# Chain 1's travelling rows carried by Pool instead of VectorE, with another lead of the masks

## The chip, the cores and the metric

The kernel runs on one core of a Trainium2 chip. The metric is the device time of one execution in microseconds. Three runs of the kernel before took 698.29, 698.85 and 702.14 us; the median is 698.85.

A core has five engines that run their own instruction queues in order and wait for each other by semaphores: TensorE (PE in the profile), VectorE (DVE), ScalarE (ACT), Pool (POOL, also GpSimd) and SyncE (SP, which here only issues loads and stores).

## What is computed

`adj` is an 8192 x 8192 matrix of zeros and ones (about 32 ones in a row, and the diagonal), `x` is 8192 x 64. For each row, the ones are ranked from left to right, the last 100 of them get weights that halve with each step away from the last, and the weighted rows of `x @ weight` are summed. Then bias and `x` are added and each row is normalized:

```python
support = input @ weight
mask = (adj != 0).astype(support.dtype)
rank = jnp.cumsum(mask, axis=1)
deg = rank[:, -1:]
k = jnp.minimum(deg, 100.0)
pos = rank - (deg - k)
w = mask * jnp.where(pos > 0, 0.5 ** (k - pos), 0.0)
out = w @ support + bias
# then layernorm(x + out) over the 64 columns
```

## The kernel before

The matrix is read transposed and from its last column on: a weight depends only on how many ones stand behind it, so the count can travel in that direction and the weights need no second look. The 8192 rows are split into two **chains** of 4096, worked on in turn; each chain has four **slabs** of 1024 rows. Within a slab the 8192 columns come in 64 blocks of 128, two at a time: 32 **pairs** of a slab, 128 steps of the whole kernel (`STEPS`), each step with both chains. The two blocks of a pair are called HI and LO.

One step of one chain goes through all engines. SyncE loads the adj blocks (two pairs of one chain at a time, 2 MB) into a ring of four tiles. VectorE compares each block with zero (lines 492 and 494, `compare`) and writes a 128 x 1024 `mask`; the ring's place is free again after that, and SyncE's next load waits for it. TensorE counts the ones behind each place by matmuls with triangular constants (`count_pair`, lines 713 and 717). ScalarE turns counts into weights by writing bits of a power of two (`weigh`, lines 447 and 449). TensorE adds up weights times support (line 745).

The **travelling rows** tie one pair to the next. After the LO block of pair i-1 is weighed, the last partition of its weights holds the count so far. `carry` (lines 503 to 512) subtracts the weights of pair i-1 from the mask of pair i on partitions 96 to 127 (`WINDOW`; only the last of them matters, the instruction takes 32): 32 x 1024 elements of two bytes. At a slab's first pair it subtracts a constant instead (line 508). TensorE's count of a pair's LO block waits for it (`carried`), in one queue for both chains; ScalarE's weights follow, and then the next carry. Before the change VectorE carries both chains.

Pool makes constants at the start, then, for each step, saves the carried rows of both chains with a small DMA (line 413, `save_row`), which waits for `carried` of both. Four times, at steps 8 to 11, it adds the bias to a slab of `x` (line 421, 128 x 1024 in fp32), and in each slab from the second on it takes an inverse square root for the norm (`invert`, line 397).

VectorE's order is written out by hand. In step i it carries chain 0, makes part of the wanted masks, carries chain 1, and makes the rest. How many masks are wanted is set by `compared_by`: those of all pairs up to a lead that `AHEAD` gives, at most `MOST` = 3 compares of a chain in one step. At the start of a slab the norm of the slab before stands in the same queue (`add_x`, `take_turned`, `square`, `find_var`, `scale`).

Of the kernel before, what the change touches and what calls it, by code (L numbers as in the profile page):

```python
def bass_decayed_graph_layernorm(nc, x_columns, adj_blocks, weight, bias, out):
# [23 lines left out]
    ALU = mybir.AluOpType  # L25
# [5 lines left out]
    GROUPS, BLOCKS, ROWS = adj_blocks.shape[1], adj_blocks.shape[3], adj_blocks.shape[4]  # L31
    CHAINS = 2
    CS = range(CHAINS)
    SLABS = N // (ROWS * CHAINS)
    PAIRS = N // P // 2
    STEPS = SLABS * PAIRS
# [3 lines left out]
    HI, LO, OVER = 0, 1, 2  # L40

    UNITS = 4
    MASKS = 7


    AHEAD = ((0, 4), (100, 3), (108, 2), (116, 1))
    SINGLE = 8
    TWO = 2
    MOST = 3
    WINDOW = slice(96, 128)  # L50
    X_LOAD, X_MASK = 20, 28
    WTS = 6
    TAKE = (2, 3)
    NORM_FIRST, NORM_AT = (4, 9), (0, 1, 4)
# [24 lines left out]
    BIAS_FIRST = 8  # L79
# [6 lines left out]
    with ExitStack() as ctx:  # L86
        def sb(name, shape, dt):
            return ctx.enter_context(nc.sbuf_tensor(name, shape, dt))
# [4 lines left out]
        def sem(name):  # L93
            return ctx.enter_context(nc.semaphore(name))

        adj_ring = [sb(f"adj_ring{r}", [P, BLOCKS, ROWS], fp32) for r in range(UNITS)]
        mask = [sb(f"mask{i}", [P, 2, CHAINS, ROWS], bf16) for i in range(MASKS)]
        left = sb("left", [P, ROWS], bf16)
        rows = [sb(f"rows{i}", [P, ROWS], bf16) for i in range(2)]
        wts = [[sb(f"wts{c}_{i}", [P, ROWS], bf16) for i in range(WTS)] for c in CS]  # L100
# [17 lines left out]
        start = sb("start", [P, 1], fp32)  # L118
# [50 lines left out]
        tables_made = sem("tables_made")  # L169
# [7 lines left out]
        x_biased = sem("x_biased")  # L177
# [14 lines left out]
        mask_ready = [sem(f"mask_ready{c}") for c in CS]  # L192
        left_ready = sem("left_ready")
        carried = [sem(f"carried{c}") for c in CS]
# [3 lines left out]
        wts_ready = [sem(f"wts_ready{c}") for c in CS]  # L198
# [5 lines left out]
        inverted = [sem(f"inverted{c}") for c in CS]  # L204
# [6 lines left out]
        def number(b, i):  # L211
            return 2 * i + (b == HI)
# [23 lines left out]


        def compared_by(i):
            j = min(STEPS, i + [ahead for first, ahead in AHEAD if i >= first][-1]) - 1
            return max(masks_made.index((j, c)) for c in CS) + 1  # L240

        places = [sum(pairs for _, _, pairs in units[:u]) for u in range(len(units))]

        def place(u):
# [63 lines left out]
        def _(pool):  # L310
# [84 lines left out]
            def invert(slab, c):  # L395
                pool.wait_ge(norm_steps[c], after_turn(slab, VAR))
                pool.tensor_tensor(inv[c][:, :], var[c][:, :], minus_half[:, :], ALU.pow)\  # L397
                    .then_inc(inverted[c], 1)

            def store(slab, c):  # L400
                pool.wait_ge(norm_steps[c], slab * NORM + SCALED)
                pool.dma_start(out[c * SLABS + slab, :, :, :], y[c][:, :, :])\
                    .then_inc(stored[c], 16)

            def save_row(i):
                slab, n = divmod(i, PAIRS)
                if n == 0 and slab >= 2:
                    pool.wait_ge(left_counted, slab - 1)
                if i == 0:
                    pool.wait_ge(rows_cleared, 2)  # L410
                for c in CS:
                    pool.wait_ge(carried[c], i + 1)
                pool.dma_start(rows[slab % 2][CHAINS * n:CHAINS * (n + 1), :],  # L413
                               mask[i % MASKS][P - 1:P, HI, :, :]).then_inc(row_saved[i % MASKS], 16)

            def add_bias(slab):
                pool.wait_ge(sup_summed, PREPS)
                pool.wait_ge(scale_steps, 1)
                pool.wait_ge(bias_loaded, 32)
                of = x_cols[:, slab * ROWS:(slab + 1) * ROWS]  # L420
                pool.tensor_tensor(of, of, bias_sb[:, :].broadcast_to([P, ROWS]), ALU.add).then_inc(x_biased, 1)

            for i in range(STEPS):
                slab, n = divmod(i, PAIRS)
                save_row(i)
                if 0 <= i - BIAS_FIRST < SLABS:
                    add_bias(i - BIAS_FIRST)
                for c in CS:
                    if slab > 0 and n == NORM_FIRST[c] + 2:
                        invert(slab - 1, c)  # L430
                    if slab > 0 and n == NORM_FIRST[c] + 5:
                        store(slab - 1, c)
# [49 lines left out]
        def _(dve):  # L482
# [19 lines left out]

            def carry(i, c):

                of = mask[i % MASKS][WINDOW, HI, c, :]
                dve.wait_ge(mask_ready[c], i + 1)
                if i % PAIRS == 0:
                    dve.tensor_scalar(of, of, start[WINDOW, 0:1], None, ALU.subtract).then_inc(carried[c], 1)
                else:
                    e = number(LO, i - 1)  # L510
                    dve.wait_ge(wts_ready[c], e + 1)
                    dve.tensor_tensor(of, of, wts[c][e % WTS][WINDOW, :], ALU.subtract).then_inc(carried[c], 1)  # L512
# [130 lines left out]
            for c in CS:  # L643
                carry(0, c)
# [6 lines left out]
            for c in CS:  # L651
                carry(1, c)
# [8 lines left out]
            for i in range(3, STEPS):  # L661
                slab, n = divmod(i, PAIRS)
                wanted = min(done + MOST, compared_by(min(i + 1, STEPS - 1)))
                first, second = (1, 0) if slab > 0 and n == TAKE[0] else (0, 1)
# [196 lines left out]
```

## Time and profile before

| | |
|---|---|
| median of the runs | 698.85 us |
| profiled execution | 698.2 us |
| its span, first to last instruction | 696.4 us |
| busy: TensorE, VectorE, ScalarE, Pool | 609.4, 570.5, 530.5, 149.5 us |
| adj, x and the rest read | 272.66 MB, 395 GB/s over the span |
| mean granted TensorE clock | 0.992 |

Busy time counts an engine's instructions on data, not its waiting. The slices of the DMA's rate show how full the memory path is, the groups how long one instruction of a kind takes and what its engine waited for, and the timeline which instructions of two engines stand beside each other. Start to start of neighbours in the timeline tells what one instruction costs its engine, which can be less than its duration where two overlap.

### The profile page before, as it was taken

What the parts mean: (1) busy time and instruction counts of PE and PEld (TensorE: products, weight loads), DVE (VectorE), ACT (ScalarE), POOL (GpSimd) and SP (SyncE); (2) the same over time, 40 slices, a digit from 0 to 9 for tenths busy, and PEclk for the clock granted to TensorE, in tenths of its full rate; (3) what the DMA queues carried; (4) which work ended last, traced back from release to release, by engine and by line L of the source; (5) the groups of instructions that cost most, each with busy time, mean ns of one, the idle gap of its engine ahead of it and who ended that gap; (6) DMA issues with size and microseconds to landing.
All of it is one profiled execution on the core that took longest, in us unless ns stands there. A gap on an engine that the chain in (4) does not pass through costs nothing.

```text
span 696.4 us, 8576 instructions
## 1 busy us (share of the span) xinstructions
PE 609.4 (88%) x2794; PEld 262.7 (38%) x2794; DVE 570.5 (82%) x849; ACT 530.5 (76%) x529; POOL 149.5 (21%) x198
## 2 busy tenths in 40 slices
PE   3797579789899998789888999978888999999995
PEld 3342224233335433333334443323333544444443
DVE  3997997787889898677888899767888788988983
ACT  0876469678786887678787798858778689999993
POOL 5011232112111232111111133211111133212121
PEclk9999999999999999999999999999999999999998
DMA  8999999999999999999999999999999989999960
GB/s 320 432 425 426 427 425 373 407 426 423 426 426 425 428 422 426 364 427 427 422 428 420 398 404 426 372 404 428 424 426 424 373 336 404 392 375 418 419 267 32
DMA packets 26268, 275.86 MB, mean 396 GB/s; under 512 B 7024, under 2 KB 7024, under 8 KB 8432
## 3 DMA queue, kind: packets, MB, share of 16 engines
q1 hardware_dynamic: 21408, 273.18, 95.1%
q0 software_dynamic: 4576, 2.11, 1.1%
q8 instruction: 23, 0.38, 0.2%
q14 instruction: 21, 0.17, 0.1%
q10 hardware_dynamic: 240, 0.02, 0.0%
HBM read 272.66 MB, written 2.10 MB: 395 GB/s over the span
## 4 chain that ended last, share of the span: by engine, by line
DMA 39%; PE 35%; DVE 19%; issue 5%; ACT 1%; DVEq 1%; POOLq 0%; POOL 0%; SPq 0%
DMA adj_ring<-in_adj_blocks 37%; PE acc L745 14%; PE count L717 13%; DVE mask L494 7%; PE count L713 6%; DVE mask L512 6%; DVE mask L492 4%; DMA x_cols<-in_x_columns 1%; PE acc L759 1%; PE count L795 1%; DVE sums L595 1%; DVE support L579 1%; ACT wts L449 1%; DVEq L491 0%; DVE y L603 0%
## 5 line engine op out<-in xcount | busy, mean ns | idle before, releaser
L449 ACT ACTIVATE wts<-count,shift 128x1024 uint16<-128x1024 f32 x256 | 281.3, 1114 | 128.0 <-PE count L717 128.0
L745 PE MATMUL acc<-wts,support 128*128 128x512 bf16 x1024 | 300.7, 380 | 0.8 <-DVE y L603 0.6
L447 ACT ACTIVATE wts<-count 128x1024 uint16<-128x1024 f32 x256 | 248.7, 1021 | 8.2 <-PE count L717 7.7
L492 DVE TENSOR_SCALAR mask<-adj_ring,absent 128x1024 bf16<-128x1024 f32 x256 | 192.6, 752 | 75.6 <-DMA adj_ring<-in_adj_blocks 60.8
L413 POOL DMA_DIRECT2D rows<-mask x128 | 112.4, 878 | 525.5 <-DVE mask L512 510.8
L717 PE MATMUL count<-mask,count_all 128*128 128x512 bf16 x512 | 154.2, 383 | 58.8 <-DVE mask L512 58.8
L512 DVE TENSOR_TENSOR mask<-mask,wts 32x1024 bf16<-32x1024 bf16 x248 | 166.4, 687 | 25.9 <-ACT wts L449 20.2
L494 DVE TENSOR_SCALAR mask<-adj_ring 128x1024 bf16<-128x1024 f32 x256 | 184.3, 720 | 0.0
L713 PE MATMUL count<-mask,count_lo 128*128 128x512 bf16 x512 | 153.3, 381 | 3.5 <-ACT wts L447 2.0
L717 PE MATMUL count<-mask,count_hi 128*128 128x512 bf16 x512 | 153.7, 382 | 1.8 <-ACT wts L449 1.8
L745 PEld LDWEIGHTS acc<-wts,support 128*128 128x128 f16 x1024 | 100.1, 98 | 124.1 <-issue 5.1
L717 PEld LDWEIGHTS count<-mask,count_all 128*128 128x128 bf16 x512 | 45.8, 98 | 132.9 <-DVE mask L512 85.6
L713 PEld LDWEIGHTS count<-mask,count_lo 128*128 128x128 bf16 x512 | 49.2, 98 | 66.5 <-ACT wts L447 21.8
L717 PEld LDWEIGHTS count<-mask,count_hi 128*128 128x128 bf16 x512 | 40.8, 98 | 80.4 <-ACT wts L449 66.2
L397 POOL TENSOR_TENSOR inv<-var,minus_half 128x8 f32<-128x8 f32 x8 | 15.5, 1932 | 11.6 <-DVE var L618 11.4
L759 PE MATMUL acc<-both_parts,sums 128*128 128x64 f32 x128 | 15.4, 275 | 0.9 <-DVE sums L595 0.9
L759 PEld LDWEIGHTS acc<-both_parts,sums 128*128 128x128 f32 x128 | 15.1, 192 | 2.9 <-DVE sums L595 2.5
L795 PE MATMUL count<-w_parts,x_cols 128*128 128x128 f32 x32 | 5.3, 341 | 10.3 <-DMA x_cols<-in_x_columns 10.3
L595 DVE SCALAR_TENSOR_TENSOR sums<-x_cols,residual,acc 128x1024 f32<-128x1024 f32 x8 | 9.9, 1276 | 3.5 <-PE acc L752 3.5
L459 ACT ACT_TABLE_LOAD x1 | 1.3, 1283 | 12.5 <-PE count L795 12.5
L542 DVE TENSOR_REDUCE largest_row<-x_cols 128x1 f32<-128x4096 f32 x1 | 4.4, 4421 | 6.6 <-DMA x_cols<-in_x_columns 6.6
L795 PEld LDWEIGHTS count<-w_parts,x_cols 128*128 128x128 f32 x32 | 5.1, 255 | 10.3 <-issue 10.3
(85 smaller groups left out, 96.6 us busy)
## 6 DMA issues: line engine op xcount, KB each, us to landing
adj_ring<-in_adj_blocks SPq DMA_DIRECT2D x118, 2048.0 KB, 15.8
adj_ring<-in_adj_blocks SPq DMA_DIRECT2D x20, 1024.0 KB, 14.8
x_cols<-in_x_columns SPq DMA_DIRECT2D x1, 2048.0 KB, 8.8
rows<-mask POOLq DMA_DIRECT2D x128, 4.0 KB, 5.9
sums<-in_adj_blocks SPq DMA_DIRECT2D x32, 64.0 KB, 12.1
out<-y POOLq DMA_DIRECT2D x6, 256.0 KB, 9.1
out<-y SPq DMA_DIRECT2D x2, 256.0 KB, 2.0
bias_sb<-in_bias ACTq DMA_DIRECT2D x2, 0.2 KB, 5.4
```

The lines of the kernel that those rows point to most:

```text
L413: pool.dma_start(rows[slab % 2][CHAINS * n:CHAINS * (n + 1), :], mask[i % MASKS][P - 1:P, HI, :, :]).then_inc(row_saved[i % MASKS], 16)
L447: act.activation(bits, count[c][:, :], ACT.Relu, scale=float(FIELD)).then_inc(wts_ready[c], 1)
L449: act.activation(bits, count[c][:, :], ACT.Relu, bias=shift[:, 0:1], scale=float(FIELD))\
L492: dve.tensor_scalar(mask[j][:, HI, c, :], ring[:, first + HI, :], 0.0, absent[:, 0:1], ALU.not_equal, ALU.add)
L494: dve.tensor_scalar(mask[j][:, LO, c, :], ring[:, first + LO, :], 0.0, None, ALU.not_equal).then_inc(mask_ready[c], 1)
L512: dve.tensor_tensor(of, of, wts[c][e % WTS][WINDOW, :], ALU.subtract).then_inc(carried[c], 1)
L595: dve.scalar_tensor_tensor(out=sums[c][:, :], in0=x_cols[:, slab * ROWS:(slab + 1) * ROWS], scalar=residual[:, c:c + 1], in1=acc[c][:, :], ...
L713: mm(counts[h], count_lo[:, :], m[:, LO, c, h * BANK:(h + 1) * BANK], start=True, stop=False)
L717: now = mm(counts[h], (count_all if b == LO else count_hi)[:, :], m[:, HI, c, h * BANK:(h + 1) * BANK], start=b == HI, stop=True)
L745: mm(halves_of(acc[c])[h], support[:, place_of(n), b, :, :].rearrange("p d s -> p (d s)"), wts[c][e % WTS][:, h * BANK:(h + 1) * BANK], st ...
L759: now = mm(acc[c][:, t * D:(t + 1) * D], sums[c][:, t * P:(t + 1) * P], both_parts[:, :], start=True, stop=True)
L795: now = mm(prep_bank[s][:, t * P:(t + 1) * P], x_cols[:, column:column + P], w_parts[:, :, :].rearrange("p h d -> p (h d)"), start=True, s ...
```

## The change

Two things change. Pool's block gets a `carry` of its own for chain 1, called at the head of each step ahead of `save_row`; VectorE's `carry` returns at once for chain 1. And the lead of the masks follows the place n in the slab: in the first slab 4 pairs, then 3, 2 and 1 from n = 6, 14 and 24 on; in the later slabs 1, 2 and 3 pairs from n = 0, 1 and 3 on, then 2 and 1 from n = 12 and 22 on. Before it was 4 up to step 99, and 3, 2 and 1 from steps 100, 108 and 116 on. (The two waits of Pool's `carry` on `x_biased` and `inverted` are on Pool's own earlier instructions.)

```diff
-    AHEAD = ((0, 4), (100, 3), (108, 2), (116, 1))
+    AHEAD_FIRST = ((0, 4), (6, 3), (14, 2), (24, 1))
+    AHEAD = ((0, 1), (1, 2), (3, 3), (12, 2), (22, 1))
...
         def compared_by(i):
-            j = min(STEPS, i + [ahead for first, ahead in AHEAD if i >= first][-1]) - 1
+            slab, n = divmod(i, PAIRS)
+            j = min(STEPS, i + [ahead for first, ahead in (AHEAD if slab else AHEAD_FIRST) if n >= first][-1]) - 1
             return max(masks_made.index((j, c)) for c in CS) + 1
...
+            def carry(i):
+                of = mask[i % MASKS][WINDOW, HI, 1, :]
+
+                slab, n = divmod(i, PAIRS)
+                if i == 0:
+                    pool.wait_ge(tables_made, 1)
+                if 0 <= i - 1 - BIAS_FIRST < SLABS:
+                    pool.wait_ge(x_biased, i - BIAS_FIRST)
+                for c in CS:
+                    if slab > 0 and n == NORM_FIRST[c] + 3:
+                        pool.wait_ge(inverted[c], slab)
+                pool.wait_ge(mask_ready[1], i + 1)
+                if i % PAIRS == 0:
+                    pool.tensor_tensor(of, of, start[WINDOW, 0:1].broadcast_to([32, ROWS]), ALU.subtract)\
+                        .then_inc(carried[1], 1)
+                else:
+                    e = number(LO, i - 1)
+                    pool.wait_ge(wts_ready[1], e + 1)
+                    pool.tensor_tensor(of, of, wts[1][e % WTS][WINDOW, :], ALU.subtract).then_inc(carried[1], 1)
...
             for i in range(STEPS):
                 slab, n = divmod(i, PAIRS)
+                carry(i)
                 save_row(i)
...
             def carry(i, c):
 
+
+                if c == 1:
+                    return
                 of = mask[i % MASKS][WINDOW, HI, c, :]
                 dve.wait_ge(mask_ready[c], i + 1)
```

What stands in VectorE's queue in the second slab, at pairs 45 and 46, before (`wts0_4` is a buffer of chain 0's weights, `wts1_4` one of chain 1's; `mask3` is the mask buffer of pair 45, the next pairs use 4, 5, 6, 0, 1, and `adj_ring1` is a tile of the ring):

```order
L512 TENSOR_TENSOR mask3<-mask3,wts0_4 32x1024
L512 TENSOR_TENSOR mask3<-mask3,wts1_4 32x1024
L492 TENSOR_SCALAR mask0<-adj_ring1,absent 128x1024
L494 TENSOR_SCALAR mask0<-adj_ring1 128x1024
L623 TENSOR_TENSOR y1<-y1,inv1 128x512
L512 TENSOR_TENSOR mask4<-mask4,wts0_0 32x1024
L492 TENSOR_SCALAR mask1<-adj_ring2,absent 128x1024
L494 TENSOR_SCALAR mask1<-adj_ring2 128x1024
L512 TENSOR_TENSOR mask4<-mask4,wts1_0 32x1024
L492 TENSOR_SCALAR mask2<-adj_ring2,absent 128x1024
L494 TENSOR_SCALAR mask2<-adj_ring2 128x1024
```

and with the change:

```order
L539 TENSOR_TENSOR mask3<-mask3,wts0_4 32x1024
L516 TENSOR_SCALAR mask5<-adj_ring3,absent 128x1024
L518 TENSOR_SCALAR mask5<-adj_ring3 128x1024
L650 TENSOR_TENSOR y1<-y1,inv1 128x512
L539 TENSOR_TENSOR mask4<-mask4,wts0_0 32x1024
L516 TENSOR_SCALAR mask6<-adj_ring0,absent 128x1024
L518 TENSOR_SCALAR mask6<-adj_ring0 128x1024
L516 TENSOR_SCALAR mask0<-adj_ring0,absent 128x1024
L518 TENSOR_SCALAR mask0<-adj_ring0 128x1024
L516 TENSOR_SCALAR mask6<-adj_ring1,absent 128x1024
L518 TENSOR_SCALAR mask6<-adj_ring1 128x1024
```

The rows with `wts1` are gone, so the compares stand closer together: pair 46 has one carry and three compares of two blocks each. And where the masks made around pair 45 were those of pairs 49 to 51 (`mask0` to `mask2`), they are now those of pairs 47 to 49 (`mask5`, `mask6`, `mask0`).

Pool's queue from pair 4 on, before (`mask4` to `mask1` are the buffers of pairs 4 to 8, whose carried rows go to `rows0`; in brackets what the instruction waits for):

```order
L413 DMA rows0<-mask4 2x1x1024 [waits carried1,carried0]
L413 DMA rows0<-mask5 2x1x1024 [waits carried1,carried0]
L413 DMA rows0<-mask6 2x1x1024 [waits carried1,carried0]
L413 DMA rows0<-mask0 2x1x1024 [waits carried1,carried0]
L413 DMA rows0<-mask1 2x1x1024 [waits carried1,carried0]
```

and with the change:

```order
L426 TENSOR_TENSOR mask4<-mask4,wts1_0 32x1024 [waits wts_ready1,mask_ready1]
L436 DMA rows0<-mask4 2x1x1024 [waits carried1,carried0]
L426 TENSOR_TENSOR mask5<-mask5,wts1_2 32x1024 [waits wts_ready1,mask_ready1]
L436 DMA rows0<-mask5 2x1x1024 [waits carried1,carried0]
L426 TENSOR_TENSOR mask6<-mask6,wts1_4 32x1024 [waits wts_ready1,mask_ready1]
L436 DMA rows0<-mask6 2x1x1024 [waits carried1,carried0]
L426 TENSOR_TENSOR mask0<-mask0,wts1_0 32x1024 [waits wts_ready1,mask_ready1]
L436 DMA rows0<-mask0 2x1x1024 [waits carried1,carried0]
L426 TENSOR_TENSOR mask1<-mask1,wts1_2 32x1024 [waits wts_ready1,mask_ready1]
```

Ahead of each saving now stands a carry of chain 1, which waits for that chain's mask and its weights; the saving behind it still waits for both chains' carries.

At the start of the third slab VectorE's queue, before (`start` is the constant that the first pair, in `mask1`, subtracts; `rows1` takes the last rows of the slab before):

```order
L508 TENSOR_SCALAR mask1<-mask1,start 32x1024
L492 TENSOR_SCALAR mask5<-adj_ring0,absent 128x1024
L494 TENSOR_SCALAR mask5<-adj_ring0 128x1024
L508 TENSOR_SCALAR mask1<-mask1,start 32x1024
L518 TENSOR_SCALAR rows1<-wts0_0 32x1024
L518 TENSOR_SCALAR rows1<-wts1_0 32x1024
L492 TENSOR_SCALAR mask6<-adj_ring0,absent 128x1024
L494 TENSOR_SCALAR mask6<-adj_ring0 128x1024
L492 TENSOR_SCALAR mask5<-adj_ring1,absent 128x1024
L494 TENSOR_SCALAR mask5<-adj_ring1 128x1024
```

and with the change:

```order
L535 TENSOR_SCALAR mask1<-mask1,start 32x1024
L516 TENSOR_SCALAR mask2<-adj_ring1,absent 128x1024
L518 TENSOR_SCALAR mask2<-adj_ring1 128x1024
L545 TENSOR_SCALAR rows1<-wts0_0 32x1024
L545 TENSOR_SCALAR rows1<-wts1_0 32x1024
L516 TENSOR_SCALAR mask3<-adj_ring2,absent 128x1024
L518 TENSOR_SCALAR mask3<-adj_ring2 128x1024
L516 TENSOR_SCALAR mask4<-adj_ring2,absent 128x1024
L518 TENSOR_SCALAR mask4<-adj_ring2 128x1024
```

The masks made here are those of the next one to three pairs (`mask2` to `mask4`), where they were those of the fourth and fifth after (`mask5`, `mask6`).

## Rows read from the trace of the kernel before

**Rows 1.** The page: busy us of each engine, share of the span, instructions.

```profile
PE 609.4 (88%) x2794; PEld 262.7 (38%) x2794; DVE 570.5 (82%) x849; ACT 530.5 (76%) x529; POOL 149.5 (21%) x198
```

**Rows 2.** The page, GB/s in 40 slices of 17.4 us.

```profile
GB/s 320 432 425 426 427 425 373 407 426 423 426 426 425 428 422 426 364 427 427 422 428 420 398 404 426 372 404 428 424 426 424 373 336 404 392 375 418 419 267 32
```

**Rows 3.** Groups of VectorE: shapes xcount | busy us, mean ns | idle before us <-releasers.

```profile
L492 DVE TENSOR_SCALAR mask<-adj_ring,absent 128x1024 bf16<-128x1024 f32 x256 | 192.6, 752 | 75.6 <-DMA adj_ring<-in_adj_blocks 60.8 <-PE count L717 8.3
L494 DVE TENSOR_SCALAR mask<-adj_ring 128x1024 bf16<-128x1024 f32 x256 | 184.3, 720 | 0.0
L512 DVE TENSOR_TENSOR mask<-mask,wts 32x1024 bf16<-32x1024 bf16 x248 | 166.4, 687 | 25.9 <-ACT wts L449 20.2
...
L508 DVE TENSOR_SCALAR mask<-mask,start 32x1024 bf16<-32x1024 bf16 x8 | 3.8, 485 | 0.2
```

**Rows 4.** Timeline from 580: start us, us, engine, line, op, xcount [idle before <-releaser].

```profile
581.60 2.19 ACT L449 ACTIVATE wts<-count,shift 128x1024 uint16<-128x1024 f32 x2 [0.38 <-PE count L717]
...
586.00 2.19 ACT L449 ACTIVATE wts<-count,shift 128x1024 uint16<-128x1024 f32 x2 [0.38 <-PE count L717]
...
586.45 0.59 PE L717 MATMUL count<-mask,count_all 128*128 128x512 bf16 x2
```

**Rows 5.** Timeline around the first bias addition, VectorE and Pool.

```profile
72.14 0.69 DVE L512 TENSOR_TENSOR mask<-mask,wts 32x1024 bf16<-32x1024 bf16 x1
72.86 0.75 DVE L492 TENSOR_SCALAR mask<-adj_ring,absent 128x1024 bf16<-128x1024 f32 x1
...
73.37 0.52 POOL L413 DMA_DIRECT2D rows<-mask  x1 [6.79 <-DVE mask L512]
...
73.53 2.84 DVE L494 TENSOR_SCALAR mask<-adj_ring 128x1024 bf16<-128x1024 f32 x1
...
73.91 1.91 POOL L421 TENSOR_TENSOR x_cols<-x_cols,bias_sb 128x1024 f32<-128x1024 f32 x1
```

**Rows 6.** Timeline around the first inversion, VectorE and Pool.

```profile
235.58 0.95 POOL L413 DMA_DIRECT2D rows<-mask  x1 [5.05 <-DVE mask L512]
...
235.74 0.70 DVE L494 TENSOR_SCALAR mask<-adj_ring 128x1024 bf16<-128x1024 f32 x1
...
236.35 0.74 DVE L492 TENSOR_SCALAR mask<-adj_ring,absent 128x1024 bf16<-128x1024 f32 x1
...
236.54 2.10 POOL L397 TENSOR_TENSOR inv<-var,minus_half 128x8 f32<-128x8 f32 x1
...
237.01 0.69 DVE L494 TENSOR_SCALAR mask<-adj_ring 128x1024 bf16<-128x1024 f32 x1
...
237.73 0.69 DVE L512 TENSOR_TENSOR mask<-mask,wts 32x1024 bf16<-32x1024 bf16 x1
```

**Rows 7.** Two stretches: us, busy of PE, PEld, DVE, ACT, POOL; clock, DMA, GB/s.

```profile
17.00:677.00 660.00, 592.36 (x2694) 250.83 (x2695) 557.51 (x829) 521.82 (x520) 135.32 (x143) 0.99 1.00 409
677.00:696.40 19.40, 11.60 (x68) 6.70 (x65) 6.63 (x11) 7.41 (x9) 3.82 (x3) 0.90 0.08 29
```

**Rows 8.** Line 421, the bias addition of Pool: ns min/median/max, first and last start.

```profile
L421 POOL TENSOR_TENSOR x_cols<-x_cols,bias_sb x4: 1905/1906/1907, 73.9 to 95.4; 128x1024 f32<-128x1024 f32 x4
```

**Rows 9.** Groups of Pool, three of its memsets.

```profile
L357 POOL MEMSET rows<- 128x1024 bf16 x2 | 1.8, 944 | 0.0
...
L321 POOL MEMSET count_all<- 128x128 bf16 x1 | 0.2, 211 | 0.0
L322 POOL MEMSET ident<- 128x128 f32 x1 | 0.2, 211 | 0.0
```

**Rows 10.** Line 494, VectorE's second compare: ns min/median/max, first and last start.

```profile
L494 DVE TENSOR_SCALAR mask<-adj_ring x256: 675/686/2866, 17.7 to 675.2; 128x1024 bf16<-128x1024 f32 x128
```

**Rows 11.** Timeline of the head: Pool's tables, first carries, first count of chain 1.

```profile
16.71 0.10 POOL L393 MEMSET minus_half<- 128x8 f32 x1
...
19.70 0.89 DVE L508 TENSOR_SCALAR mask<-mask,start 32x1024 bf16<-32x1024 bf16 x2
...
23.49 0.61 PE L713 MATMUL count<-mask,count_lo 128*128 128x512 bf16 x2 [0.29 <-DVE support L579]
```


## Prediction

> **What bounds the kernel now.** I read the page first. The span is 696.4 us; the profiled execution took 698.2, so 1.8 us lie around the span, and the median of the runs shown is 698.85, 0.65 above it. No engine is full: TensorE is busy 88%, VectorE 82%, ScalarE 76%, Pool 21% [rows 1]. The DMA slices are: most stand at 420 to 428 GB/s, and the slow ones (364, 372, 336, 267) are few [rows 2]. All of adj is 8192 x 8192 x 4 bytes, 268.4 MB; for 128 pairs that is 2.10 MB a pair, or 4.91 us at 427 GB/s. VectorE's waits say the same: the longest is for adj to land, 60.8 us in all, then 20.2 us for ScalarE's weights and 8.3 for TensorE [rows 3]. In the part that is bound by the chain TensorE to ScalarE and back instead, a pair takes 4.40 us: the first weighing of a pair starts at 581.60 and the next pair's at 586.00 [rows 4]. So the present limits of a pair are DMA 4.91 us, then TensorE with ScalarE 4.40 us, then VectorE.
>
> VectorE's own need comes from the groups and from the starts of neighbours. A pair takes four compares and two carries [rows 3]. Start to start, a compare with absent takes 0.67 us; the other takes 0.61 ahead of a compare and 0.72 ahead of a carry; a carry takes 0.72 [rows 5, 6]. With two carries that is 2 x 0.67 + 0.61 + 0.72 + 2 x 0.72 = 4.11 us a pair. It fits under 4.91 with 0.8 us to spare.
>
> **What the change takes from VectorE.** Of its work between 17 and 677 us, 557.5 us [rows 7], chain 1's carries go: 124 at 687 ns [rows 3] and 4 at 485 ns (half of the eight of the other form [rows 3]), 85.2 + 1.9 = 87.1 us. That leaves 470.4 us.
>
> **What it gives to Pool, and what that costs VectorE.** The trace has no Pool instruction of exactly this form. The nearest is the bias addition: two inputs, 1024 elements in each partition, 1905 to 1907 ns, four times [rows 8]. The new one has 1024 elements of 2 bytes on 32 partitions. Neither should make it shorter. Pool's memsets take the same time for 128 elements of 4 bytes and of 2 bytes (211 ns), and 1024 of 2 bytes take 944 [rows 9]. Time follows the elements in a partition. So I take 1.91 us.
>
> The price is in the timeline around the first bias addition [rows 5]. VectorE's compare starts at 73.53, Pool's addition at 73.91, and the compare takes 2.84 us where its kind has a median of 0.686 [rows 10]: it ends 0.55 us after the addition does, so it stood still while Pool streamed. All four additions do this to a compare, and the longest of all 256, 2.87 us, is one of them [rows 10]. The one shown cost VectorE 2.84 - 0.69 = 2.15 us.
>
> The Trainium skill ("SBUF — State Buffer", section "Who interferes with whom") has a rule for it: an instruction of Pool and one of VectorE that reads on both its ports, or two SBUF inputs, share a port pair as an exclusive lock, held for the whole instruction. The bias additions agree. The eight inversions do not: one took 2.10 us on 128x8 elements while VectorE's compares beside it took 0.74 and 0.69 and its carry 0.69 [rows 6]. So by these rows what locks is the streaming, and a carry streams throughout. By the rule a hold is the instruction's own length, 1.91 us by the row, and the sum below would be 31 us lower.
>
> Bounds for one hold: below, 1.2 us, if two-byte inputs came through in half the time (1.91 / 2 + the 0.25 that VectorE lost beyond Pool's own time); above, 3.1 us, if two true tensors and a write took three streams of 944 ns, plus the 0.25. (The bias is one value read again and again, so two true tensors may be dearer.) I take 2.15, the row of the instruction nearest in form. The skill's "GPSIMD Engine Reference", section 3.1, states 4497 ns for an addition of 2048 elements in each partition; halved, as an estimate, 2.25 us instead of 1.91, by which the sum below would be some 44 us higher.
>
> 128 holds x 2.15 = 275.2 us. With the 470.4 that is 745.6 us. Add the gaps that are not counted as busy: 0.03 us on each side of 128 carries and of some 60 others (a carry is 687 ns, but 0.72 from start to start), about 10. VectorE then needs 756 us in the stretch in which it had 660; for a pair 4.11 - 0.72 + 2.15 = 5.54 us, over the DMA's 4.91 and the 4.40 of TensorE and ScalarE. VectorE becomes the bound. Its wait for adj (60.8 us) goes altogether, because the ring is always full, and what is late next is every mask. Of its other waits (28.5 us for ScalarE and TensorE [rows 3]) I keep 8: chain 0's weights come one count and one weighing, 0.59 + 1.10 and signals, under 2 us after its carry [rows 4], while VectorE has 4.8 us of other work before the next carry. The short ones of alternating pairs stay: loads come in units of two pairs, so one pair holds three compares of masks and the next one; the next needs 0.72 + 1.28 + 2.15 = 4.15 us, 0.25 less than the 4.40 that TensorE and ScalarE want.
>
> **What I cost at nothing.** *Chain 1's own path.* Its weights of a pair are ready at 583.79 (two weighings from 581.60 for 2.19) and its next count with the carried rows starts at 586.45 [rows 4]: 2.66 us of room in a pair of 4.40, 3.17 in one of 4.91, 3.8 in one of 5.54. Pool's carry takes 0.54 us to start (a carry of VectorE ends at 72.83, Pool's next instruction starts at 73.37 [rows 5]), up to 0.69 for the compare in progress, and 1.91: 2.45 to 3.14. It fits. Without that room TensorE, which serves both chains in one queue, would stand at chain 1's count, and chain 0 behind it. *Pool's queue.* A carry and the saving of a row (0.52 to 0.95 us [rows 5, 6]) fill under 3 us of a pair, with an inversion of 2.1 us [rows 6] on top at eight places. *The masks' lead.* AHEAD moves compares to later pairs on VectorE and adds none; with VectorE full and the ring full their sum is what counts. If VectorE were not the bound, a smaller lead would free the ring later and cost the DMA a few us at each slab, or save as much by bringing carries forward: I allow 10 us either way. *The head.* Pool's first carry must wait for its tables, done at 16.81, and for chain 1's first compare, done before 19.70; from there it needs some 2.5 us, and chain 1's first count stood at 23.49 [rows 11].
>
> **Sum.** 17.0 (head) + 756 + 8 + 19.4 (from 677 to the end [rows 7]; the stores and norms there stay) = 800.4 us of span, + 1.8 = 802 us. That is 104 us above the profiled execution, 15%.
>
> **The rivals.**
> *A. The lock bites less, and the kernel is faster.* It decides from holds under some 1.4 us on, where VectorE's pair falls under 4.91. If a hold costs 1.2 us, VectorE needs 470.4 + 153.6 + 10 = 634 us, 4.6 a pair: the DMA remains the bound, and VectorE reaches its compares sooner. At best the slow slices [rows 2] vanish: 268.4 MB at 427 GB/s are 629 us of the 660, so up to 30 us; a third of it gives 688. For it: Pool is busy 21% of the time [rows 1], and on 32 partitions only a quarter of its lanes work. Against it: the four stretched compares and the memsets.
> *B. A hold of about 1.5 us.* 470.4 + 192 + 10 + 8, 36.4 of head and end, and 1.8 make 719 us. For it: part of a hold may fall where VectorE waits anyway, or in its instructions that read PSUM; against it: a full VectorE leaves no waits to fall into.
> *C. Chain 1's latency alone.* With no hold at all, Pool's carry, one count and one weighing make 2.45 to 3.14 + 0.59 + 1.10 + signals, 4.3 to 5.0 us a pair, about the DMA's 4.91: no change, near 698.
> *D. Above the range.* Three streams: 470.4 + 128 x 3.1 + 10 + 8 + 36.4 + 1.8 = 923 us. For it: nothing in the rows but two true inputs; against it: the bias addition already carries two reads and a write in 1.91 us.
> That the change does nothing is no rival: in VectorE's order chain 1's carries are gone.
>
> **How the numbers follow.** My forecast, the hold on a full VectorE, 73%: its own range is 755 (a hold of 1.91 us, Pool's own time, and the 8 us of waits absorbed, 763, less some overlap) to 845 (holds of 2.45 us, 840, and a little). B 9%, A 10%, C 3%, D 5%. The range 712 to 848 leaves out A, C, most of D and the edges of the others, about 2 in 10. Faster by over 0.5% (3.5 us, about what a measurement of this kernel can tell from no change) 0.10, within it 0.03, slower 0.87.
>
> **What would show it.** In the new profile: Pool's carry at about 1.9 us, 124 times; at each of them a compare or a carry of VectorE stretched by about 2 us, so that the compares' mean rises from 752 and 720 ns; VectorE's busy share near 95%; its wait for adj close to nothing; SP's queue waiting longer for masks, and the DMA slices flat near 360 to 380 GB/s rather than 425. TensorE should wait most for VectorE's masks. I would be wrong if VectorE's instructions keep 0.69 to 0.75 us beside Pool's carries (A or C), if Pool's carry takes 1 us or 3, or if the longest wait is TensorE's for Pool with VectorE idle beside it: then chain 1's path, and not the port, would be the bound.

## The result and the profile after

The changed kernel takes 778.98 us (median; 777.01 to 780.11), the kernel before, on the same chip, 698.68 us. The ratio is 1.115, with a 95% interval of 1.113 to 1.117: 80 us slower. The forecast was 802 us, with 712 to 848 as its range.

The page of the changed kernel: busy time and share of each engine, the DMA's rate in 40 slices of 19.5 us, and of the longest chain the shares by engine.

```profile
span 778.2 us, 8523 instructions
...
PE 645.1 (83%) x2740; PEld 274.1 (35%) x2794; DVE 689.9 (89%) x721; ACT 533.9 (69%) x529; POOL 439.7 (56%) x326
...
GB/s 334 429 426 424 415 245 362 424 323 325 382 390 365 414 313 382 373 356 379 380 420 351 428 392 266 374 418 279 375 418 375 368 416 293 395 374 339 363 69 28
...
DVE 44%; PE 27%; POOL 11%; issue 9%; DMA 3%; ACT 3%; DVEq 1%; POOLq 0%; SPq 0%
```

VectorE has 128 instructions fewer than in [rows 1] and is busy 119 us longer. The DMA's rate, mostly 420 to 428 before [rows 2], now changes from slice to slice between 245 and 429 until the last two. In the chain that ends last (the work followed back from the last instruction, at each step to what released it) VectorE has 44%, and the DMA 3%. In the kernel before, the largest share was the DMA's:

```profile
DMA 39%; PE 35%; DVE 19%; issue 5%; ACT 1%; DVEq 1%; POOLq 0%; POOL 0%; SPq 0%
```

Groups of VectorE and Pool in the changed kernel: busy us, mean ns of one, then the idle time before them and its releaser.

```profile
L426 POOL TENSOR_TENSOR mask<-mask,wts 32x1024 bf16<-32x1024 bf16 x124 | 304.6, 2456 | 187.0 <-ACT wts L473 141.5
L516 DVE TENSOR_SCALAR mask<-adj_ring,absent 128x1024 bf16<-128x1024 f32 x256 | 280.3, 1095 | 3.9
L518 DVE TENSOR_SCALAR mask<-adj_ring 128x1024 bf16<-128x1024 f32 x256 | 279.2, 1091 | 0.0
...
L539 DVE TENSOR_TENSOR mask<-mask,wts 32x1024 bf16<-32x1024 bf16 x124 | 103.1, 831 | 55.6 <-ACT wts L473 52.7
```

Against [rows 3] the same compares, on the same data, take 1095 and 1091 ns instead of 752 and 720, and chain 0's carry 831 instead of 687. The compares' idle time, 75.6 us before, most of it for adj, is 3.9: adj is always there. Where the longer means come from is seen one by one. Timeline of VectorE in the changed kernel, inside the second slab: start us, us, engine, line, operation.

```profile
385.33 0.68 DVE L518 TENSOR_SCALAR mask<-adj_ring 128x1024 bf16<-128x1024 f32 x1
386.04 0.69 DVE L539 TENSOR_TENSOR mask<-mask,wts 32x1024 bf16<-32x1024 bf16 x1
386.76 0.75 DVE L516 TENSOR_SCALAR mask<-adj_ring,absent 128x1024 bf16<-128x1024 f32 x1
387.43 2.62 DVE L518 TENSOR_SCALAR mask<-adj_ring 128x1024 bf16<-128x1024 f32 x1
389.96 0.74 DVE L516 TENSOR_SCALAR mask<-adj_ring,absent 128x1024 bf16<-128x1024 f32 x1
```

And Pool's in the same stretch:

```profile
385.40 0.70 POOL L436 DMA_DIRECT2D rows<-mask  x1 [0.54 <-POOL mask L426]
386.82 2.67 POOL L426 TENSOR_TENSOR mask<-mask,wts 32x1024 bf16<-32x1024 bf16 x1 [0.71 <-ACT wts L473]
```

Pool's carry is recorded from 386.82 to 389.49. The compare that runs when it starts (386.76) keeps its 0.75 us; the next one, started at 387.43, takes 2.62 and ends at 390.05. So Pool first lets the compare in progress finish and then keeps VectorE out: 2.62 - 0.69 = 1.93 us lost. Over the whole trace, VectorE's instructions that are over 0.1 us longer than is usual for their kind number 4 before, 8.6 us in all (the four bias additions), and 121 after, some 217 us in all (214 to 221, by what is taken as the usual length). Of Pool's 124 carries 114 hit an instruction of VectorE, for 1.88 us on average.

The same stretches as in [rows 7] of the changed kernel: busy us of TensorE, its weight loads, VectorE, ScalarE, Pool; clock, DMA share, GB/s.

```profile
17.00:758.00 741.00, 627.11 (x2645) 261.06 (x2700) 677.67 (x704) 526.13 (x521) 424.03 (x271) 0.94 0.92 364
758.00:778.20 20.20, 12.01 (x63) 7.34 (x61) 6.33 (x10) 6.44 (x8) 5.35 (x4) 0.77 0.07 27
```

VectorE works 677.7 of 741 us, 91%. Without the lost time that is 460 us of work, a little under the forecast's 470.

### The profile page after: what moved, and what is told of

Same layout as the page of the kernel before. It is cut to its first block, busy times and chain, and to the rows that moved or that the text cites. A ratio compares the mean times of both kernels' runs of the same rounds, so it can differ in the third digit from the quotient of the medians.

```text
span 778.2 us, 8523 instructions
## 1 busy us (share of the span) xinstructions
PE 645.1 (83%) x2740; PEld 274.1 (35%) x2794; DVE 689.9 (89%) x721; ACT 533.9 (69%) x529; POOL 439.7 (56%) x326
## 4 chain that ended last, share of the span: by engine, by line
DVE 44%; PE 27%; POOL 11%; issue 9%; DMA 3%; ACT 3%; DVEq 1%; POOLq 0%; SPq 0%
DVE mask L518 21%; DVE mask L516 16%; PE count L744 13%; POOL mask L426 10%; PE acc L772 7%; DVE mask L539 4%; PE count L740 4%; ACT wts L473 3%; DMA adj_ring<-in_adj_blocks 2%; PE acc L786 2%; DMA x_cols<-in_x_columns 1%; POOL inv L399 1%; PE count L822 1%; DVE support L606 1%; DVE sums L622 1%
## 5 line engine op out<-in xcount | busy, mean ns | idle before, releaser
L426 POOL TENSOR_TENSOR mask<-mask,wts 32x1024 bf16<-32x1024 bf16 x124 | 304.6, 2456 | 187.0 <-ACT wts L473 141.5
L516 DVE TENSOR_SCALAR mask<-adj_ring,absent 128x1024 bf16<-128x1024 f32 x256 | 280.3, 1095 | 3.9
L518 DVE TENSOR_SCALAR mask<-adj_ring 128x1024 bf16<-128x1024 f32 x256 | 279.2, 1091 | 0.0
L744 PE MATMUL count<-mask,count_all 128*128 128x512 bf16 x511 | 162.4, 401 | 89.7 <-DVE mask L539 67.5
L744 PE MATMUL count<-mask,count_hi 128*128 128x512 bf16 x510 | 159.6, 396 | 3.4 <-ACT wts L473 1.8
L436 POOL DMA_DIRECT2D rows<-mask x128 | 87.9, 687 | 121.0 <-DVE mask L539 71.0
L539 DVE TENSOR_TENSOR mask<-mask,wts 32x1024 bf16<-32x1024 bf16 x124 | 103.1, 831 | 55.6 <-ACT wts L473 52.7
L786 PE MATMUL acc<-both_parts,sums 128*128 128x64 f32 x128 | 21.7, 344 | 15.2 <-DVE sums L622 15.2
L786 PEld LDWEIGHTS acc<-both_parts,sums 128*128 128x128 f32 x128 | 21.1, 256 | 17.6 <-DVE sums L622 17.2
L399 POOL TENSOR_TENSOR inv<-var,minus_half 128x8 f32<-128x8 f32 x8 | 16.3, 2038 | 11.4 <-DVE var L645 11.0
L421 POOL TENSOR_TENSOR mask<-mask,start 32x1024 bf16<-32x1024 bf16 x4 | 7.8, 1950 | 9.0 <-DVE mask L518 9.0
```

Of the source, the lines that this page charges most:

```text
L426: pool.tensor_tensor(of, of, wts[1][e % WTS][WINDOW, :], ALU.subtract).then_inc(carried[1], 1)
L516: dve.tensor_scalar(mask[j][:, HI, c, :], ring[:, first + HI, :], 0.0, absent[:, 0:1], ALU.not_equal, ALU.add)
L518: dve.tensor_scalar(mask[j][:, LO, c, :], ring[:, first + LO, :], 0.0, None, ALU.not_equal).then_inc(mask_ready[c], 1)
L744: now = mm(counts[h], (count_all if b == LO else count_hi)[:, :], m[:, HI, c, h * BANK:(h + 1) * BANK], start=b == HI, stop=True)
L786: now = mm(acc[c][:, t * D:(t + 1) * D], sums[c][:, t * P:(t + 1) * P], both_parts[:, :], start=True, stop=True)
```

## Experiments

Two theories stand against each other. *P* (the forecast): Pool's streaming keeps VectorE's instructions from starting, and VectorE becomes the bound. *L* (the rival): nobody would mind that, but chain 1's weights now go through Pool, which is slower, and TensorE waits for its carry in a queue that serves both chains.

**1. The lead of the masks by itself, and Pool's carry without it.**

```diff
 # e2_new_lead: kernel before, with the change's table
-    AHEAD = ((0, 4), (100, 3), (108, 2), (116, 1))
+    AHEAD_FIRST = ((0, 4), (6, 3), (14, 2), (24, 1))
+    AHEAD = ((0, 1), (1, 2), (3, 3), (12, 2), (22, 1))
...
 # e1_pool_old_lead: kernel after, with the table of before
```

> The kernel before with the new lead of the masks alone; VectorE carries both chains. Theory P: VectorE needs 4.11 us of a pair, under the 4.91 of the DMA, and no hold but the four bias additions: 688 to 706 us, as I allowed 10 us either way. Theory L: the same, nothing is carried by Pool. Theory D (the lead bears a good part of the 80 us): 720 us or more.

> Pool carries chain 1 as in the change, but the masks have the lead of the kernel before (4 pairs, at the end 3, 2, 1). Theory P (Pool's streaming stops VectorE, which becomes the bound): 1.88 us for each hold that hits stay, since 114 of 124 hit in the changed kernel; VectorE has more masks to make while chain 0's weights are on their way, so its 52.7 us of waiting for them shrink: 740 to 775 us. Theory L (chain 1's path through Pool, 2.46 us of carry where VectorE's takes 0.69, is the bound and TensorE stands for it): the lead does not shorten that path, 775 to 795 us. If the lead is what costs (theory D): near 700 us.

The lead by itself: 701.35 us, ratio 1.0025 (1.0003 to 1.0046), some 2 us. Pool's carry with the old lead: 765.01 us, 1.095 (1.092 to 1.098); 117 of its 124 carries hit, for 1.90 us each. So Pool's carry makes the loss, and the new lead adds 14 us to it, which it does not cost alone. Where: the second step of slabs 2, 3 and 4, from first weighing to first weighing, takes 14.9, 13.9 and 14.9 us in the changed kernel, 7.9, 9.7 and 7.1 with the old lead, 6.6 to 6.7 before. These three steps are 19 us longer with the new lead, some of which is won back elsewhere. VectorE's wait for chain 0's weights is 52.7 us in the changed kernel, and with the old lead (total us, times, longest):

```profile
DVE mask L537 <- ACT wts L471: 31.8, 33, 5.0
```

The trace of the changed kernel shows what the new table does to VectorE's order. In the step before each place where the second half of the table lowers the lead (before 14 and 24 of the first slab, 12 and 22 of the others) no mask is wanted. VectorE then waits: 38 of the 55.6 us that it stands idle before chain 0's carries fall on the one or two carries after such a step. At a slab's start, where the lead rises again, more masks are wanted than with the old one (8 compares of two blocks in the first three steps, 7 in e1), and VectorE is busy for 39.8 of the 43.7 us of the three long steps. So I read the 14 us as masks moved out of stretches in which VectorE now waits into stretches in which the others wait for it. The holds alone do not make the long steps: in e10 below, with the new table and no carry of chain 1 at all, they take 13.1, 11.4 and 11.5 us, yet the whole kernel is hardly slower than the one before. No run took the start of a slab by itself.

**2. Four kernels that take the wait and the streaming apart.** The three new ones start from the change and leave chain 1's carry out on VectorE and on Pool. e10 puts nothing in its place. e9 lets Pool compute a small power when the carry would run, and TensorE wait for it. e8 lets Pool subtract two 32 x 1024 tiles into a tile that nobody uses, and TensorE wait for nothing.

```diff
 # e10_neither: chain 1 not carried
-                    pool.tensor_tensor(of, of, wts[1][e % WTS][WINDOW, :], ALU.subtract).then_inc(carried[1], 1)
...
-                    pe.wait_ge(carried[c], i + 1)
+                    if c == 0:
+                        pe.wait_ge(carried[c], i + 1)
 # e9_wait_no_stream: instead
+                pool.tensor_tensor(spare[2][:, :], spare[0][:, :], spare[1][:, :], ALU.pow).then_inc(late, 1)
...
+                    pe.wait_ge(late if c == 1 else carried[c], i + 1)
 # e8_stream_no_wait: instead, TensorE as in e10
+                pool.tensor_tensor(spare[WINDOW, :], spare[WINDOW, :], other if i >= 4 else spare[WINDOW, :],
+                                   ALU.subtract).then_inc(spare_made, 1)
```

> From the changed kernel: chain 1's travelling rows are left out altogether; Pool does nothing in their place and TensorE does not wait for them. VectorE is relieved of chain 1's carries at no price. All theories: the DMA's 4.91 us a pair remains, and with VectorE at 3.39 us of a pair the slow slices shrink: 675 to 697 us. This is the floor from which the next two are read.

> Chain 1's travelling rows left out; TensorE's count of chain 1 waits for a Pool power on 128x9 elements that starts when the carry would, 0.15 us after chain 1's weights, and takes about 2.4 us, so the path is that of the changed kernel (2.64 us from the weights to the carried rows) with next to nothing streamed. Theory P: 678 to 712 us, since 2.6 us is inside the room of 2.66 to 3.17 us. Theory L: 755 us or more. Theory M: about 725 us.

> As the one before (chain 1's travelling rows left out), but in each step Pool subtracts two 32x1024 two-byte tiles into a spare one at the time at which the carry would start, and TensorE does not wait for it. Theory P: VectorE is stopped as in the changed kernel, 470 us + 128 holds of about 1.85 + gaps and head and tail: 745 to 780 us. Theory L: nobody waits, 675 to 705 us. If both have a share (theory M, the two add up): about 735 us, and the next about 725.

| chain 1 off VectorE | TensorE does not wait for Pool | TensorE waits for Pool |
|---|---|---|
| Pool streams nothing | 699.77 (e10) | 703.92 (e9) |
| Pool streams 32 x 1024 | 774.62 (e8) | 778.98 (the change) |

The streaming costs 75 us in either column. The wait costs some 4 us in either row, at the edge of what these runs tell apart (e8's lie between 771.0 and 777.7, the change's between 777.0 and 780.1). That is P, and L for some 4 us at most. The path that L speaks of is nearly as long in e9 as in the change: from the end of chain 1's weighing to the end of Pool's instruction it takes 2.41 us (median), in the change 2.64. Groups of e9, in columns as above:

```profile
L428 POOL TENSOR_TENSOR spare<-spare 128x9 f32<-128x9 f32 x128 | 278.8, 2178 | 177.4 <-ACT wts L475 136.2
L518 DVE TENSOR_SCALAR mask<-adj_ring,absent 128x1024 bf16<-128x1024 f32 x256 | 196.9, 769 | 93.3 <-DMA adj_ring<-in_adj_blocks 72.7
L520 DVE TENSOR_SCALAR mask<-adj_ring 128x1024 bf16<-128x1024 f32 x256 | 178.0, 695 | 0.0
```

And of e8:

```profile
L427 POOL TENSOR_TENSOR spare<-spare,support 32x1024 bf16<-32x1024 bf16 x124 | 301.0, 2428 | 182.9 <-issue 116.7
L518 DVE TENSOR_SCALAR mask<-adj_ring,absent 128x1024 bf16<-128x1024 f32 x256 | 276.8, 1081 | 3.9
L520 DVE TENSOR_SCALAR mask<-adj_ring 128x1024 bf16<-128x1024 f32 x256 | 265.3, 1036 | 0.0
```

Pool is busy for about as long in both (279 and 301 us), with instructions of 2.2 and 2.4 us. Beside the powers the compares keep 769 and 695 ns and wait for adj; beside the subtractions they take 1081 and 1036 and wait for nothing. In e8 116 of 128 subtractions hit, for 1.85 us each.

e10 missed what was expected of it. VectorE without chain 1's carries, and with nothing in their place, gains nothing: 1.0026 (1.0015 to 1.0038). Its groups of compares and carries:

```profile
L506 DVE TENSOR_SCALAR mask<-adj_ring,absent 128x1024 bf16<-128x1024 f32 x256 | 195.5, 764 | 101.8 <-DMA adj_ring<-in_adj_blocks 86.5
...
L529 DVE TENSOR_TENSOR mask<-mask,wts 32x1024 bf16<-32x1024 bf16 x124 | 86.7, 699 | 90.1 <-ACT wts L463 87.9
```

The 87 us that VectorE no longer works it waits: 86.5 us for adj where it was 60.8 [rows 3], 87.9 for ScalarE's weights where it was 20.2. The new lead is in e10 too, and costs about as much by itself (e2, 1.0025); the relief under the old lead was not run. e10 also helps to read the size of the loss. Between 17 and 677 us VectorE works 466.4 of 660 us in e10 and has 194 to spare; e8's lost time, some 214 us, falls in part into that slack: the kernel grows by 75 us, and 139 vanish in the waits.

**3. Half the elements.** Pool's carry on 512 of the 1024 columns; the other half is not carried.

```diff
-                of = mask[i % MASKS][WINDOW, HI, 1, :]
+                of = mask[i % MASKS][WINDOW, HI, 1, 0:BANK]
...
-                    pool.tensor_tensor(of, of, wts[1][e % WTS][WINDOW, :], ALU.subtract).then_inc(carried[1], 1)
+                    pool.tensor_tensor(of, of, wts[1][e % WTS][WINDOW, 0:BANK], ALU.subtract).then_inc(carried[1], 1)
```

> The changed kernel with Pool's carry on 512 of the 1024 columns; the other half of chain 1's rows is left out. The hold falls from 1.88 to about 1.0 us (half the elements, and some 0.1 us fixed). Theory P: VectorE's pair is 3.39 + 1.0 = 4.4 us and a little for the norm, under the DMA's 4.91: 685 to 708 us. Theory L: the path is 1.0 us shorter, but 1.6 us of Pool's carry is still more than VectorE's 0.69: 700 to 740 us.

700.78 us, 1.0046 (1.003 to 1.0061). The time lies in the range of either theory, so it is the hold that tells: 106 of 124 carries hit, for 0.945 us each: half of 1.88. The instruction itself (ns: least, median, most):

```profile
L426 POOL TENSOR_TENSOR mask<-mask,wts x124: 1148/1367/1719, 28.3 to 678.6; 32x512 bf16<-32x512 bf16 x124
L516 DVE TENSOR_SCALAR mask<-adj_ring,absent 128x1024 bf16<-128x1024 f32 x256 | 214.2, 837 | 46.3 <-DMA adj_ring<-in_adj_blocks 39.6
```

With holds of 0.95 us VectorE still waits 39.6 us for adj: the DMA is the bound again, and 100 us of lost time cost under 5. The forecast put the point from which a hold decides at 1.4 us; 0.95 proved harmless and 1.88 not, so the point lies between, as forecast. But the gain that rival A expected there does not come.

**4. Streaming beside the kernel before, and delay in it.** Two coarser runs. e3 adds to the kernel before a subtraction of Pool on a spare tile, in each step, which nobody waits for. e4 adds a power that TensorE's count of chain 1 waits for after VectorE's carry.

```diff
 # e3_stream_beside
+                pool.tensor_tensor(spare[WINDOW, :], spare[WINDOW, :], spare[WINDOW, :], ALU.subtract)\
+                    .then_inc(spare_made, 1)
 # e4_delay_only
+                pool.wait_ge(carried[1], i + 1)
+                pool.tensor_tensor(spare[1][:, :], spare[0][:, :], minus_half[:, :], ALU.pow).then_inc(late, 1)
...
-                    pe.wait_ge(carried[c], i + 1)
+                    pe.wait_ge(late if c == 1 else carried[c], i + 1)
```

> The kernel before, and in each step one more Pool subtraction of 32x1024 two-byte elements on a spare tile, which starts when chain 1's carry could and for which no other engine waits. Theory P: each stops VectorE for about 1.88 us, so its work grows from 557 to about 780 us in the stretch of 660, and the time to 820 to 880 us, more than the changed kernel since VectorE still carries chain 1 as well. Theory L: nobody waits for it, 697 to 706 us.

> The kernel before, but TensorE's count of chain 1 waits for a Pool instruction of about 2.0 us on 128x8 elements (a power, as the inversions, which stopped no compare), started when VectorE has carried chain 1. Chain 1's path is then at least as long as in the changed kernel (0.69 + some 0.15 + 2.0 against 2.46), with next to nothing streamed. Theory P: no compare is stretched; where the path runs over its room of 2.7 to 3.2 us a pair grows by up to 0.5 us: 699 to 745 us. Theory L: 775 us or more.

e3: 810.75 us, 1.159 (1.156 to 1.163), a little below what was expected, since its subtraction, which reads one tensor twice, holds VectorE for 1.63 us only (124 of 128 hit); why it holds for less was not tested. All kinds of VectorE's frequent instructions are hit, the carry too:

```profile
L531 DVE TENSOR_TENSOR mask<-mask,wts 32x1024 bf16<-32x1024 bf16 x248 | 240.8, 987 | 16.5 <-ACT wts L468 10.5
...
L511 DVE TENSOR_SCALAR mask<-adj_ring,absent 128x1024 bf16<-128x1024 f32 x256 | 241.8, 944 | 6.1
```

e4: 748.19 us, 1.070 (1.067 to 1.072), just over what P allowed for it. It is no fair copy of the change's path: behind VectorE's carry the power ends 3.62 us (median) after the weighing, 1 us later than the change's 2.64. It shows that L's mechanism exists. Its power stretched no instruction of VectorE, and TensorE waited for it (total us, times, longest):

```profile
PE count L731 <- POOL spare L434: 98.6, 114, 3.4
```

At 3.62 us the wait costs 49 us, at 2.41 (e9) 4. The room that the forecast read, 2.66 us [rows 4], lies between.

**5. A way to something faster.** In the kernel before the bias additions are the only holds, and the first lead is a choice. e6 puts the bias on VectorE, e11 makes the first lead five pairs instead of four, e12 does both.

```diff
 # e6_bias_on_vector
-                pool.tensor_tensor(of, of, bias_sb[:, :].broadcast_to([P, ROWS]), ALU.add).then_inc(x_biased, 1)
+                dve.tensor_scalar(of, of, bias_sb[:, 0:1], None, ALU.add).then_inc(x_biased, 1)
 # e11_lead_five
-    AHEAD = ((0, 4), (100, 3), (108, 2), (116, 1))
+    AHEAD = ((0, 5), (100, 3), (108, 2), (116, 1))
```

> The kernel before with its four bias additions on VectorE (128x1024, one input, about 0.69 us each) instead of Pool, where each stopped VectorE for 2.15 us. VectorE is relieved of 4 x 1.46 = 5.8 us in the first slab. Theory P with the DMA as the bound: only the two slow slices near 105 to 140 us (3 us of transfer lost) can shrink: 694 to 698 us, or no change. If VectorE's time counted in full: 692 us.

> The kernel before with masks five pairs ahead instead of four up to step 99. If the DMA's stalls at the slabs' starts (about 19 us lost below 427 GB/s in the slices from 6 to 35) come from VectorE making no further mask while TensorE and ScalarE are late there, one more pair of lead takes up to 5 us at each of three slabs: 685 to 695 us. If the stalls are set elsewhere, or the fifth mask makes the carries late: 697 to 703 us.

> Both of the two edits before: the bias additions on VectorE and the lead of five pairs. The sum of their effects if they are separate: 682 to 694 us if the longer lead helps, 694 to 702 us if it does not.

e6: 698.26 us, 1.0006 (0.9995 to 1.0017); no instruction of VectorE is stretched any more, and it changes nothing. e11: 730.25, 1.046 (1.043 to 1.050); e12: 728.42, 1.043 (1.041 to 1.046); both took longer than any case that was expected of them. With five pairs ahead a mask's buffer is wanted again before its carried row is saved (VectorE's wait in e11: total us, times, longest):

```profile
DVE mask L492 <- DMA rows<-mask: 48.9, 22, 4.1
```

No version that was run beats the kernel before.

## Why the prediction held, and where it was off

**The cause held.** Pool's streaming keeps VectorE out, VectorE becomes the bound, and its wait for adj goes: experiments 2 and 3 show it.

**The sum was 22 us too long** (span 800.4 against 778.2), and that is what remains of larger errors of opposite sign: that it came so near is in part luck. Between the head and the end it gave 470.4 of work, 275.2 of holds and 18 of gaps and waits. Measured are 460, 217 and 63.

- *The step "128 holds x 2.15" was mis-sized, by 58 us.* A hold is 1.88 us, and 114 of 124 carries make one, since some fall where VectorE waits. The 2.15 came from the bias addition of [rows 5], and it was no typical hold. In the kernel before, the four compares that were held start 0.32 to 0.40 us ahead of the addition's recorded start and all end 0.56 us after its end. In the changed kernel the instructions held by the bias additions start 0.36 to 0.98 us after it, end 0.55 us after it, and lose 1.08 to 1.64 us; those held by the carries start behind the carry's recorded start too. So what VectorE loses depends on where its next instruction stands. Pool's small DMA does not explain it, as it stands in front of the additions in both kernels. Why the compare ahead was held in the one, while in the other a compare that started 0.24 us ahead ran through, no run shows. The Trainium skill ("SBUF — State Buffer", section "Who interferes with whom") has the lock held for the whole instruction. The powers differ: at 2.2 us they stretched nothing in e9. The carry's recorded 2.46 us against a loss of 1.88 does not speak against it, since the record holds a wait (below).
- *The step of gaps and waits was mis-sized, by 45 us the other way.* I kept 8 us of waits for weights, with the argument that VectorE has 4.8 us of other work before the next carry. It waits 52.7 us for chain 0's weights, and most of that stands where the new lead leaves it no mask to make (experiment 1); with the old lead it still waits 31.8 us, and why that much was not tested.
- *Its own work* was 10 us less than I took. Most of that is no error of size: the 557.5 us that I started from held the 8.6 us of the old bias holds, and the measured 460 is without any hold.

The point from which a hold decides follows from the whole stretch: (660 - 480.4) / 128 = 1.4 us. The figures for one pair, which leave out the norm, would have given 1.5, and rival A's 634 us are 4.95 us a pair by the stretch, not 4.6.

**"Pool's carry about 1.9 us" missed.** In the changed kernel (ns: least, median, most):

```profile
L426 POOL TENSOR_TENSOR mask<-mask,wts x124: 2115/2456/2978, 28.9 to 756.9; 32x1024 bf16<-32x1024 bf16 x124
```

The recorded time holds the wait for the compare in progress, which I had added as a term of its own. A carry with no instruction of VectorE beside it, from the timeline:

```profile
106.85 2.12 POOL L426 TENSOR_TENSOR mask<-mask,wts 32x1024 bf16<-32x1024 bf16 x1 [3.21 <-ACT wts L473]
```

Where a compare is in progress, the recorded time grows with what is left of it: 2.34 us with 0.35 left, 2.67 with 0.69 left. So the carry by itself takes 2.12 us, 0.2 more than I took. From weights to carried rows it is 2.64 us (median), inside my 2.45 to 3.14, but by errors that offset each other. The start was faster than the 0.54 I took: in the timeline above 0.15 us, from the end of the weighing at 386.67 to 386.82. The estimate of 2.25 us from the Trainium skill ("GPSIMD Engine Reference", section 3.1) lies inside the recorded range, nearer to the 2.12 than the 1.91 of the row, and above the 1.88 that VectorE loses.

**"The masks' lead costs nothing where VectorE is the bound" was wrong.** Just there it costs 14 us (experiment 1); alone, where I allowed 10 us either way, some 2.

**What would show it.** The compares' means rose to 1095 and 1091. VectorE's share is 91% rather than 95%, because of the waits. The DMA's slices are not flat at 360 to 380: their mean is 364, but they swing from 245 to 429; I put that down to the unequal length of a slab's steps. SyncE waits longer for masks (total us, times, longest):

```profile
SPq L279 <- DVE mask L518: 639.4, 124, 11.5
```

Before, the same wait was 561.6 us. TensorE waits most for VectorE's carry, not for plain masks, and less for Pool's:

```profile
PE count L744 <- DVE mask L539: 67.5, 42, 3.6
...
PE count L744 <- POOL mask L426: 15.3, 19, 1.9
```

**The rivals.** C holds as e9: without holds the path alone gives 704 us, where near 698 was said. A's point from which a hold decides, 1.4 us, agrees with e5, but its gain isn't there: e10, with VectorE freer still, is no faster. B's 1.5 us is below the measured 1.88, though its reason is real for the 10 carries that hit nothing. D's three streams are excluded by the 1.88 us.

## What to carry to other kernels

Before work is moved from VectorE to Pool, look in the trace for one instruction of Pool that streams many elements and see what VectorE's instruction beside it takes: the price is paid by VectorE, in elements streamed, and not by Pool's own idle time. Ask as well what the relief is worth if the move were free: here it was nothing (e10, with the change's lead): VectorE only waited longer for the DMA and for ScalarE. Once VectorE is the bound, its order counts as well: a table of leads that cost 2 us where the DMA was the bound cost 14 there. A lost time that falls into an engine's waits costs next to nothing up to a point, and most of its length beyond it: with the same lead, holds of 0.95 us in each pair (100 us lost) cost 3 us in all (e5), holds of 1.88 us (some 214 us lost) cost 77 (e8).

## What the runs showed of the hardware

- VectorE's loss follows the elements that Pool streams in each partition: 1.88 us for 1024 and 0.945 for 512, some 1.84 ns each, with two-byte elements on 32 partitions. Powers of about 2.2 us on 128 x 8 and 128 x 9 elements stretched nothing (e4, e9). A subtraction that reads one tensor twice held it for 1.63 us (e3), so the number of elements is not all.
- VectorE's subtraction of two tensors was stretched too, and compares with a single tensor input no less; it is the one that starts next, as in the timeline above, that is hit.
- The granted clock of TensorE fell after VectorE had kept it waiting, in part through a hold. Windows of the changed kernel, in the columns of [rows 7]:

```profile
402.00:407.10 5.10, 1.34 (x6) 0.34 (x5) 5.07 (x6) 2.33 (x3) 3.15 (x2) 1.00 1.00 426
407.10:413.90 6.80, 5.72 (x22) 4.31 (x23) 6.15 (x9) 1.02 (x1) 0.54 (x1) 0.50 0.99 417
413.90:420.00 6.10, 6.05 (x37) 3.81 (x37) 4.70 (x7) 4.13 (x4) 2.12 (x1) 1.00 0.92 339
```

In the first VectorE is full, and one of its compares is held:

```profile
404.32 2.61 DVE L518 TENSOR_SCALAR mask<-adj_ring 128x1024 bf16<-128x1024 f32 x1
```

TensorE works 1.34 of 5.1 us there, waiting for the norm's sums behind that compare. Then it has work again, at 0.50 of its clock (1.2 instead of 2.4 GHz) for 6.8 us, in the second step of the third slab, one of those that take 14 us. The mean granted clock is 0.941, where it was 0.992. A hold is not needed for it: in e10, without one, the same step has a mean clock of 0.85 over 11.4 us. What the lower clock costs by itself wasn't measured, but it does not explain the 80 us: e10's runs have a mean clock of 0.958 to 0.968 and take 700 us, e3's two have 0.975 and 0.983 and take 811.
